# The order in which GpSimd gathers own and last pairs in the last attention stage of a macaron layer

## What was changed

POOL's order in the last attention stage: first all own pairs, then the 16 last pairs. Before, it was own 4, L0, L1, own 5, L2, L3, own 6, L4, L5, own 7, L6, L7, L8 to L15. Number and kind of the instructions, the waits of each gather and the order on the other engines stay.

```
                     gp.wait_ge(gathered[c % 2].sem, (c - c % 2) * 32 + 64)
-                    if ph["last"] and i >= 4:
-                        for n in range(2 * i - 8, 2 * i - 6):
-                            last_pair(ph, n)
                 if ph["last"] and b == PB:
-                    for n in range(PB, PB * len(ph["last"])):
+                    for n in range(PB * len(ph["last"])):
                         last_pair(ph, n)
```

## What the kernel has to compute

```
x = x + 0.5 * ffn(layernorm(x))      # layer 0 of the experts
x = x + attn(layernorm(x))
x = x + 0.5 * ffn(layernorm(x))      # layer 1 of the experts

# ffn: 16 experts, two per token, softmax over the two router scores, plus a shared expert
out = einsum('nk,nkd->nd', combine, down_all) + sh_hidden @ sh_down.T

# attn: the first 256 tokens attend causally to themselves; the other 1792 attend to
# 64 compressed rows made of those 256; 16 heads of 16
initial_out = causal_self_attn(initial);  remaining_out = cross_attn(remaining, comp)
```

## Where the time went without the edit

| what | us |
|---|---|
| median of 3 runs | 1761.8 (1752.37 to 1766.24) |
| span of the profiled execution, first to last instruction | 1859.2 |
| profiled span over the median | 1.055 |

### Profiler output for the unedited kernel

How to read it: one execution, slowest core, us unless ns; L and a number is a source line. 1 busy time by engine, 2 the same in 40 slices (tenths; PEclk the granted TensorE clock), 3 DMA queues, 4 the chain that set the end, 5 groups by cost and what they waited for, 6 DMA issues and landing times. The chain is left out here.

```text
span 1859.2 us, 35672 instructions
## 1 busy us (share of the span) xinstructions
PE 1470.4 (79%) x11274; PEld 1241.7 (67%) x11275; DVE 1063.1 (57%) x3355; ACT 614.9 (33%) x1254; POOL 842.1 (45%) x1060
## 2 busy tenths in 40 slices
PE   3988976999987889788787889699783649699760
PEld 3888876988875558655685668588552439598650
DVE  4688745644436676757765775243654666473332
ACT  2333312444433333243223332244331213244220
POOL 4545795555553200221183007655424535656636
PEclk9999987999997999899887989799777769799785
DMA  3643323556553113312231022356423551365555
GB/s 110 197 142 110 99 72 103 167 162 154 162 158 111 46 61 97 111 38 69 69 118 59 24 75 72 112 166 159 137 71 95 159 164 58 108 156 168 159 163 181
DMA packets 175219, 215.72 MB, mean 116 GB/s; under 512 B 18800, under 2 KB 156144, under 8 KB 175088
## 3 DMA queue, kind: packets, MB, share of 16 engines
q0 software_dynamic: 28416, 77.63, 16.3%
q1 hardware_dynamic: 100976, 92.32, 15.6%
q10 hardware_dynamic: 45696, 44.05, 7.3%
HBM read 119.56 MB, written 94.37 MB: 115 GB/s over the span
## 5 line engine op out<-in xcount | busy, mean ns | idle before, releaser
L778 POOL DMA_INDIRECT rows_and_results<-normalised_by_token,rows_of_slots x336 | 319.6, 951 | 227.8 <-PE bank L1608 143.2
L718 POOL DMA_INDIRECT gathered_results<-slot_results,slot x128 | 122.2, 955 | 301.4 <-DVE combined_rows L1447 229.6
L1388 DVE TENSOR_TENSOR rows_transposed_low<-bank,rows_transposed_high 128x512 fp32r<-128x512 f32 x168 | 116.0, 691 | 245.2 <-ACT rows_transposed_high L897 174.7
L1619 PE MATMUL bank<-expert_gate_up_high,rows_transposed_high 128*128 x672 | 212.9, 317 | 29.8 <-DVE rows_transposed_low L1388 14.8
L1620 PE MATMUL bank<-expert_gate_up_low,rows_transposed_high 128*128 x672 | 196.0, 292 | 3.6 <-issue 3.3
L1621 PE MATMUL bank<-expert_gate_up_high,rows_transposed_low 128*128 x672 | 194.7, 290 | 0.0
L1775 PE MATMUL bank<-expert_down,hidden_work 128*128 x672 | 187.8, 404 | 2.8 <-DVE hidden_work L1404 2.3
L793 POOL TENSOR_SCALAR keys_high<-iota,place_in_page_of_choice 128x128 fp32r<-128x128 f32 x96 | 57.7, 601 | 288.2 <-issue 225.2
L1619 PEld LDWEIGHTS bank<-expert_gate_up_high,rows_transposed_high 128*128 128x128 f32 x672 | 133.9, 199 | 46.3 <-issue 44.7
L1619 PE MATMUL bank<-rows_transposed_high,shared_gate_up_high 128*128 128x256 f32 x512 | 160.9, 314 | 1.1 <-DVE hidden_work L1121 1.1
L1620 PE MATMUL bank<-rows_transposed_low,shared_gate_up_high 128*128 128x256 f32 x512 | 154.5, 302 | 0.0
(11 more groups left out here) (275 smaller groups left out, 3700.3 us busy)
## 6 DMA issues: line engine op xcount, KB each, us to landing
slot_results<-rows_and_results ACTq DMA_DIRECT2D x168, 256.0 KB
partial_sums<-rows_and_results SPq DMA_DIRECT2D x96, 256.0 KB, 2.1
rows_and_results<-partial_sums SPq DMA_DIRECT2D x72, 256.0 KB, 2.7
normalised_by_token<-normalised_rows SPq DMA_DIRECT2D x64, 256.0 KB, 3.2
rows_and_results<-in_L_attn_hidden_states SPq DMA_DIRECT2D x32, 256.0 KB, 3.1
normalised_rows<-partial_sums SPq DMA_DIRECT2D x24, 256.0 KB
out<-normalised_rows SPq DMA_DIRECT2D x24, 256.0 KB
rows_and_results<-normalised_by_token,rows_of_slots POOLq DMA_INDIRECT x336
```

Source lines behind the costliest of these rows:

```text
L718: gp.indirect_dma_start(into[:, t, k, :], None, ys[part], bass.IndirectOffsetOnAxis(ap=slot[:, b, k, 2 * i + t:2 * i + t + 1], axis=0))\
L778: gp.indirect_dma_start(rows[:, i % NS, t, :], None, norm_d, bass.IndirectOffsetOnAxis(ap=listed[:, page:page + 1], axis=0))\
L1388: dve.tensor_tensor(flat(xt_l[:, k]), bank[k][:], flat(xt_h[:, k]).bitcast(F32), ALU.subtract)\
L1619: pe.matmul(out_, lh, rh, start=first, stop=False)
```

## On the chip

Change in run time: -1.1%.

The changed kernel takes 1740.6 us (median of 4 runs, 1735.6 to 1748.0) against 1763.9 (4 runs, 1752.4 to 1766.2). The ratio is 0.9888 with a 95% interval of 0.9857 to 0.9919: about 20 us faster (the two medians lie 23 us apart).

The account below looks back on a forecast made before the run. The prediction took a chain of waits, not an engine, to bound passes 2 and 3 of the last attention stage. Its terms, 11.79 - 1.3 + 11.16 = 21.6 us less, gave 1741 us, range 1732 to 1753.

Parts of the forecast that it names:

- Passes 2 and 3 without the waits: Last attention stage: DVE's waits of 11.79 us for own 6 and 11.16 us for own 7 go.
- new wait for L3: Pass 2: with own 6 in hand, DVE comes to L3's sum before L3 lands and waits 1.3 us.
- L0 and L1 behind own 7: Pass 1: the two gathers now run after own 7; L1 lands 2.0 us early, so cost zero.
- the first rival: Pass 1: L1 comes late by about 9 us, so only some 12.4 us are gained, 1749 us; chance 0.15.
- Own 5 early: Before pass 1: own 5 starts at 1348.6 us, not 1355.76; nothing is saved before pass 2.
- The sum: Whole kernel: 11.79 - 1.3 + 11.16 = 21.6 us less, a median of 1741 us.
- What carries through: From L6 on: gathers take as long as before, so the stage's end and all behind it move by 21.6 us.
- The bound of 24.7 us: Last attention stage: the most POOL's row of gathers allows if none waited for DVE after L2's start, 1737 us.
- The price that the trace and the Trainium skill see differently: Issues of own 6 to L1: by the two-port rule, slow beside DVE's work; 10.9 us more if all took 1.63 us.
- That the waits hang on the load of the partial sums and stay: Rival, passes 2 and 3: the load comes last, not the gather, so 23 us of waits stay, 1762; chance 0.06.
- That the clock gives the time back: Rival, behind the stage: a lower TensorE clock stretches the remaining 340 us, giving back 39.2 us, 1780 or above; chance 0.03.

Follow-up runs that it names:

- e2: Kernel before with own 6 alone moved ahead of L2, own 7 left behind L5: 1747.9 us against 1762.1 in the same session, ratio 0.9908.
- e3: Changed kernel, but L0 and L1 stay ahead of own 5: 1738.65 us, ratio 0.9874.
- e5: Changed kernel, but L0 alone stays ahead of own 5: 1736.3 us, ratio 0.9849.
- e8: Changed kernel, unedited, run once more for a second profile: 1741.85 us, ratio 0.9881.
- e1: Kernel before, unedited, run once more for a second profile: 1770.9 us in one run; that session's median for it is 1762.1.
- e7: Kernel before with own 5 alone moved ahead of L0 and L1: 1760.55 us against 1760.35, ratio 1.0001.
- e4: Changed kernel without POOL's wait for the landing of each last pair (DVE still waits for it): 1726.48 us, ratio 0.9781.

## Review

### Why the prediction was right, and where its terms were off

The predicted 1741 us was met, with 1740.6 measured. The mechanism was the one predicted, but two terms set at nothing were not nothing: L1's lateness cost 6.3 us and own 5's earliness gave 2.9. That the total came out this near is luck in part.

*Passes 2 and 3 without the waits: right.* The prediction had pass 2 at about 15.7 us and pass 3 at 17.7; they took 14.68 and 17.58. Against the second profile of before that is 10.8 + 12.5 = 23.3 us, where the prediction had 21.6. The missing part is mainly its 1.3 us of new wait for L3. That wait was there in e2, e3 and e5 (0.8 us), and almost none in the changed kernel (0.4 in e8), because DVE, late from L1, came to it later.

*L0 and L1 behind own 7: the step that failed.* "I take the cost as zero", with a cover of 2.0 us. The length of the gathers was right: the prediction put L1's landing 1384.4 - 1348.6 = 35.8 us behind own 5's issue, and it was 34.9. The cover was not. By the earlier trace rows DVE comes to L1 1386.44 - 1347.84 = 38.6 us after its combination of own 3 ends. In e1, the same program, it came to L1 at 1321.42, 32.3 us after that end (1288.22 + 0.87). In the changed kernel it was at L1's place, less the wait, at 1311.60 - 5.73 = 1305.87, which is 29.9 us after it (1275.09 + 0.88). So of the 8.7 us that were missing, 6.3 lay in the one execution from which the cover was read (the nine later profiles, of all these orders, have 20.4 to 23.5 us of self-attention work, not 30.4; PE's lower clock there is most of it, as e1 shows), and 2.4 in own 5, whose earliness lets DVE come sooner (next point). L1 was 5.7 us late, and pass 1 grew by 6.3. So the first rival happened by about two thirds of its 9.2 us, for a reason that it did not name: not slow gathers, but an early DVE. e3 and e5 show the price by taking it away.

*Own 5 early: valued too low.* "Less than zero it can't be", since DVE does not wait there for a gather that sets its pace. That is right of the first profile, with its 6.35 us of wait for ACT behind own 5, and wrong of e1: there ACT had the high part of pair 1's queries ready at about 1305.4 (its split began at 1304.81 and took 0.60), and DVE came to them only at 1307.81, behind own 5's layer norm. With own 5 early, DVE waits for ACT instead (the 3.03 above). So some 2 to 3 us of the 6.44 came through: before pass 1 23.39 became 20.45, with PE's granted clock up from 0.87 to 0.92 as well, and in e7, with own 5 alone early and the clock at 0.87 as in e1, 21.30. As a gain in the time this is not confirmed (e7). Both terms set at nothing thus failed for one reason: each was a small slack, read from the stretch in which that one execution was unlike the others.

*The sum.* In stretches: -2.9 + 6.3 - 10.8 - 12.5 + 0.2 = -19.7, against -21.6. The total came out nearer than its parts, since their errors (1.7 and 2.9 us too little gain, 6.3 too little cost) have opposite signs.

*What carries through, and the bound.* Passes 4 and on kept their length, as said: POOL's gathers set them, and e4 shows it from the other side. The bound of 24.7 us held for this change, but it took two things as given. One is the start of L2: in e5, another order, L2 starts 31.8 us after the start of own 3's combination and not 34.1 as in e1, and the stretch lost 24.9 us, a little more than the bound. The other is the 7.76 us per gather, of which e4 removed the part that was waiting.

*The price that the trace and the Trainium skill see differently.* The Trainium skill's page "SBUF — State Buffer", section "SBUF: two separate sides", says that GpSimd can't write DMA descriptors while DVE runs an operation in a two-port mode. The prediction took DVE's self-attention work for such operations, and no row shows in which mode they run. Of the 16 issues of own 6 to L1, 14 took 0.94 or 0.95 us, and two (the first of own 6 and of L1) 1.14 and 1.15; none took 1.63. The prediction had put 10.9 us on such slowness; these rows show 0.4 of it.

*The other rivals.* That the waits hang on the load of the partial sums and stay: fell, they are gone, and e2 takes one away by its gather's place alone. That the clock gives the time back: fell; behind the stretch the changed kernel takes 1738.1 - 1423.66 = 314.4 us, the second profile of before 1769.2 - 1456.51 = 312.7, so 1.7 us more, not 39; in the nine later profiles this part takes 312.3 to 315.1 us, whatever the order.

### What to carry to other kernels

When one engine's queue feeds two streams to one consumer, its order should be the order in which the consumer asks; here DVE asked for own 6 before L2, and each swap of the two cost about 12 us, while putting everything of one stream first overshot and made the other late by 6. Take a thin cover (2 us here) from a profile whose time is near the median, or from two profiles; a wait of 12 us stands in any of them, a cover of 2 does not. The sign here was the granted clock of the stretch: 0.70, and 0.84 to 0.92 in the nine later profiles. And look at what the issuing engine itself waits for: where the consumer waits for a landing anyway, and another wait keeps the buffers apart, the issuer need not wait for it.

### What the runs showed of the hardware that was not expected

A gather of four indirect DMAs keeps POOL for 5.0 us (four times 0.95 and the gaps of 0.30), and has landed 2.0 to 3.7 us after its last issue: these are POOL's waits for the landings of last pairs in the changed kernel. Without the wait for that landing the next gather starts 0.30 us after the last issue where its buffer is free, sooner than the 2.0 us that the gather ahead took at least to land, and the DMA share of pass 4 rises from 0.53 to 0.67 (169 to 194 GB/s). That is worth 19.3 us of the stretch (148.57 to 129.27), and 14 to 15 us between the medians of different sessions (1740.55 and 1741.85 to 1726.48): nearly as much as the whole change. The same wait in the gathers of the own pairs was not taken away, nor was a third buffer for the last pairs tried.
